# A non-local block on one core: four stage buffers in place of six

## The chip, the cores and the metric

The kernel runs on one core of a Trainium2 chip. A core has a matmul engine (TensorE, PE in the profile), three engines for element-wise work (VectorE, ScalarE and GpSimd: DVE, ACT and POOL), and SyncE (SP), which here issues the transfers between HBM and the on-chip memory SBUF. The five run their own instruction streams and meet at semaphores. The metric is the device time of one execution in microseconds (us), lower is better.

## The reference

x has 2 images of 256 channels and 80 x 80 = 6400 positions in float32. Per image:

```python
g_x = _proj(x, g_w, g_b).reshape(b, CI, n).transpose(0, 2, 1)
theta_x = _proj(x, theta_w, theta_b).reshape(b, CI, n).transpose(0, 2, 1)
phi_x = _proj(x, phi_w, phi_b).reshape(b, CI, n)
f = jnp.einsum('bnc,bcm->bnm', theta_x, phi_x)
f_div_C = jax.nn.softmax(f, axis=1)
y = jnp.einsum('bnm,bmc->bnc', f_div_C, g_x)
y = y.transpose(0, 2, 1).reshape(b, CI, h, w)
W_y = _proj(y, W_w, W_b)
return W_y + x
```

`_proj` is a 1 x 1 convolution with bias; CI is 128, n is 6400. The softmax runs over the first of the two position axes, so each column m of the 6400 x 6400 matrix is normalised by itself.

## The kernel before

**Tiling.** The positions m are taken in 50 tiles of 128 (TILES), for each image in turn; tile T has period T, T from 0 to 99, and two more periods drain the pipeline. In period T TensorE multiplies phi of tile T with theta of all 6400 positions, in 7 steps of up to 1024 columns, each of three matmul passes (the operands are split into a high and a low part, so that fast passes reach float32). VectorE moves each step out of its PSUM pair with a running maximum (L675). One period later ScalarE takes the exponentials and rounds them to the high part, GpSimd makes the low part (L571), and one more period later TensorE multiplies them with g, and VectorE adds the products into `y_sum` (L687; L685 for the first tile of an image).

**Theta.** Ahead of the periods of an image, theta of all positions is projected from x: `STRIPS` = 8 strips of 800 columns, each of two blocks of `HALF` = 400. TensorE does four matmuls a strip (L480), then raises `pair_filled`; ScalarE (L559) and VectorE (L714) take the result out. For image 0, tile 0 is projected between strips 3 and 4.

**Output.** In period 52 image 0 is finished beside the periods of image 1. For each strip of 800 columns TensorE multiplies `y_sum` with the output weights (L422, two halves of the 256 channels, one PSUM pair each), and VectorE adds bias and x in place (L635), two instructions a strip. Strips 0 and 1 stand ahead of step 0, strips 2 and 3 ahead of steps 1 and 2, strips 4 and 5 ahead of step 3, 6 ahead of step 4 (behind the projection of a tile, L406 and L409), 7 ahead of step 5. Image 1 is finished the same way in the last period, each strip as soon as its columns of `y_sum` are complete.

**Stage buffers.** All x for theta, all x that is added to the output, and all outputs pass through `stage`, STAGES = 6 buffers of 400 columns (two channel halves, 400 KB each) used in turn: buffer u % STAGES for the u-th use. SyncE issues all of these transfers in one order that is written out in the code:

- `load_theta(b, i)` loads block i; from the STAGES-th on it waits until `pair_filled` says that the strip STAGES blocks earlier has been multiplied.
- `load_residual(b, i)` loads block i of x again for the output, once the store that last used its buffer has landed (`stage_out`).
- `output(b)`, for block i: wait at even i until both adds of the strip are done, store block i, and for image 0 then `load_residual(0, i - 1 + STAGES)`.

For image 1 four strips of x do not go through `stage` but through `spare`, which lies in the scores of tile 98 and is free by then: `spare_of` gives them strips STAGES // 2 to STAGES // 2 + 3, so strips 3 to 6. Strips 0 to 2 are loaded ahead into the six stage buffers, and strip 7 is loaded into two of them again once their outputs are stored. The tiles' own x (`x_tile`, L286) goes through the same queue.

Of the kernel before, what the change touches and what calls it, by code (L numbers as in the profile page):

```python
# [5 lines left out]
def build_non_local_block(nc, x, g_wT, g_b, theta_wT, theta_b, phi_wT, phi_b, out_wT, out_b, out):  # L6
# [17 lines left out]
    B, C, H, W = x.shape  # L24
# [16 lines left out]
    HALF = 400  # L41
    STRIP = 2 * HALF
    STRIPS = N // STRIP
    STAGES = 6
    BLOCKS = N // HALF

    xf = x.rearrange("b (k p) h w -> b p k (h w)", p=P)
# [3 lines left out]
    with ctx:  # L51
        def sb(name, shape, dt=f32):
            return ctx.enter_context(nc.sbuf_tensor(name, shape, dt))

        def sem(name):
            return ctx.enter_context(nc.semaphore(name))
# [16 lines left out]
        probs_lo = sb("probs_lo", [P, N], f32r)  # L73
        stage = sb("stage", [P, STAGES, KC, HALF])
        x_tile = [sb(f"x_tile{i}", [P, KC, P]) for i in range(2)]
# [21 lines left out]
        x_tile_in = [sem(f"x_tile_in{i}") for i in range(2)]  # L97
        stage_in = [sem(f"stage_in{i}") for i in range(STAGES)]
        stage_out = [sem(f"stage_out{i}") for i in range(STAGES)]
        spare_in = [sem(f"spare_in{i}") for i in range(N // (KC * STRIP))]  # L100
# [118 lines left out]
        def output_use(b, j, o):  # L219

            T = (b + 1) * TILES + 2
            if b < B - 1:
                ahead = next(i for i in range(STEPS) if strips_ahead(i) > j)
                return use(T, ahead, extra(T)) - HB * (strips_ahead(ahead) - j) + o

            return period_base(LAST + 1, extra(LAST)) - 1 + HB * j + o
# [34 lines left out]
        def output_stage(b, i):  # L261
            return BLOCKS * (2 + b) + i - 2 * SPARES * (b == B - 1 and i >= STAGES + 2 * SPARES)

        SPARES = N // (KC * STRIP)
# [3 lines left out]
        def spare_of(b, j):  # L270
            n = j - STAGES // 2
            return n if b == B - 1 and 0 <= n < SPARES else None

        assert B == 2 and BLOCKS % 2 == 0 and STAGES % 2 == 0

# [3 lines left out]
        def _(sp):  # L279
# [24 lines left out]
            def load_residual(b, i):  # L304
                u = output_stage(b, i)
                if stores_before(u):

                    sp.wait_ge(stage_out[u % STAGES], stores_before(u))
                else:

                    sp.wait_ge(pair_filled, theta_use(B - 1, (BLOCKS + i - STAGES) // 2) + 1)
                load_stage(b, i, u)
# [11 lines left out]
            def output(b):  # L324

                for i in range(BLOCKS - 2 * (b == B - 1)):

                    if i % 2 == 0:
                        sp.wait_ge(pair_drained, output_use(b, i // 2, HB - 1) + 1)
                    n = spare_of(b, i // 2)  # L330
                    if n is None:
                        s = output_stage(b, i) % STAGES
                        sp.dma_start(outf[b, :, :, i * HALF:(i + 1) * HALF], stage[:, s, :, :]
                                     ).then_inc(stage_out[s], 16)
                    elif i % 2 == 0:
                        sp.dma_start(outf[b, :, :, i * HALF:i * HALF + STRIP], spare[n][:, :, :]
                                     ).then_inc(spare_out, 16)
                    if b < B - 1 and i >= 1 and i - 1 + STAGES < BLOCKS:
                        load_residual(b, i - 1 + STAGES)
                    if b == B - 1 and STAGES <= i < STAGES + 2:  # L340

                        load_residual(b, i + 2 * SPARES)

# [19 lines left out]
            for t in (3, 4):  # L363
                load_tile(1, t, t % 2)
            output(0)
            load_tile(1, 5, 1)
            for t in range(6, TILES):
                load_tile(1, t, t % 2)
            for i in range(STAGES):
                load_residual(1, i)  # L370
            load_spares()
            output(1)

            s = output_stage(B - 1, BLOCKS - 2) % STAGES
# [374 lines left out]
```

## Time and profile before

| | |
|---|---|
| median of three runs | 1914.1 us (1913.99 to 1915.1) |
| the profiled execution | 1913.66 us, its span 1911.9 us |
| TensorE busy | 1896.1 us, 99% |
| VectorE busy | 1654.8 us, 87% |
| GpSimd busy | 1537.1 us, 80% |
| ScalarE busy | 1291.8 us, 68% |
| chain of work that ended last | TensorE 97%, DMA 1%, VectorE 1% |
| transfers | 29 GB/s over the span, in three stretches: start, middle and end |

Times inside the trace count from the start of the span. A wait is put down to what ended it. The queue of SyncE is shown as SPq; a row with xN stands for N instructions that followed each other.

### The profile page before, as it was taken

The numbers are of one execution on the slowest core, as the hardware profiler recorded it, in microseconds if no ns is written. First come the engines' busy times: TensorE is split into PE (matmuls) and PEld (weight loads), VectorE is DVE, ScalarE is ACT, GpSimd is POOL, SyncE is SP. The second block draws the span as 40 slices with busy tenths as digits, with TensorE's granted clock in tenths as the row PEclk, the third lists the DMA queues.
The fourth block names the chain that finished last, engine by engine and source line by source line (L and its number), as shares of the span: only waits on it lengthen the run. The fifth ranks groups of instructions, "written<-read, shape, count | busy, mean of one in ns | idle before, by whom it ended". The sixth has DMA issues, their size and how long they took to land.

```text
span 1911.9 us, 23654 instructions
## 1 busy us (share of the span) xinstructions
PE 1896.1 (99%) x8856; PEld 1561.0 (82%) x8856; DVE 1654.8 (87%) x2550; ACT 1291.8 (68%) x918; POOL 1537.1 (80%) x603
## 2 busy tenths in 40 slices
PE   8999999999999999999999999999999999999998
PEld 5888888888888888888777888888888888888885
DVE  4888888888888888888688888888888888888887
ACT  2777777677677677677555767767767767767762
POOL 0888888888888888888466888888888888888883
PEclk9999999999999999999999999999999999999999
DMA  6000000000000000000443000000000000000106
GB/s 212 9 9 7 9 9 6 9 7 9 9 6 9 9 6 9 9 6 9 142 141 96 7 9 6 9 9 6 9 9 7 9 9 7 9 9 6 61 1 223
DMA packets 52784, 54.53 MB, mean 29 GB/s; under 512 B 3520, under 2 KB 50624, under 8 KB 52672
## 3 DMA queue, kind: packets, MB, share of 16 engines
q1 hardware_dynamic: 51136, 52.44, 8.6%
q8 instruction: 71, 1.16, 0.3%
q10 hardware_dynamic: 1536, 0.59, 0.1%
q14 instruction: 41, 0.34, 0.1%
HBM read 39.91 MB, written 13.11 MB: 28 GB/s over the span
## 4 chain that ended last, share of the span: by engine, by line
PE 97%; DMA 1%; DVE 1%; ACT 0%; SPq 0%; issue 0%; DVEq 0%
PE y_pair L397 44%; PE pair L397 44%; PE pair L480 2%; PE pair L409 2%; PE pair L406 2%; PE pair L422 2%; DMA out_dram<-stage 1%; ACT scores L533 0%; DVE scores L675 0%; DMA stage<-in_x_dram 0%; DMA w_theta<-in_theta_wT_dram 0%; DVE y_sum L687 0%; DVE stage L635 0%; DVE probs_lo L644 0%; DVE theta_lo L714 0%
## 5 line engine op out<-in xcount | busy, mean ns | idle before, releaser
L571 POOL TENSOR_TENSOR probs_lo<-scores,probs_hi 128x2048 fp32r<-128x2048 f32 (+2 forms) x399 | 1453.2, 3669 | 100.0 <-ACT probs_hi L508 100.0
L675 DVE TENSOR_SCALAR_CACHE_REDUCE scores<-pair 128x1024 f32<-128x1024 f32 (+1 forms) x700 | 776.4, 1109 | 125.1 <-PE pair L397 66.3
L508 ACT ACTIVATE probs_hi<-scores 128x2048 fp32r<-128x2048 f32 (+2 forms) x400 | 615.2, 1539 | 324.6 <-PE y_pair L397 321.5
L687 DVE TENSOR_TENSOR y_sum<-y_pair,y_sum 128x1024 f32<-128x1024 f32 (+1 forms) x686 | 761.2, 1110 | 79.8 <-PE y_pair L397 3.9
L533 ACT ACTIVATE scores<-scores,neg_max 128x6400 f32<-128x6400 f32 x100 | 565.9, 5659 | 4.1 <-DVE neg_max L698 4.1
L397 PE MATMUL pair<-theta_hi,phi_lo 128*128 128x512 f32 (+1 forms) x1300 | 409.5, 390 | 3.2 <-DVE scores L675 2.4
L397 PE MATMUL y_pair<-probs_hi,g_lo 128*128 128x512 f32 (+1 forms) x1300 | 400.9, 383 | 3.1 <-DVE y_sum L687 2.4
L397 PE MATMUL pair<-theta_lo,phi_hi 128*128 128x512 f32 (+1 forms) x1300 | 400.0, 383 | 0.0
L397 PE MATMUL y_pair<-probs_lo,g_hi 128*128 128x512 f32 (+1 forms) x1300 | 398.8, 382 | 0.0
L397 PE MATMUL y_pair<-probs_hi,g_hi 128*128 128x512 f32 (+1 forms) x1300 | 398.6, 382 | 0.0
L397 PE MATMUL pair<-theta_hi,phi_hi 128*128 128x512 f32 (+1 forms) x1300 | 398.3, 381 | 0.0
L397 PEld LDWEIGHTS y_pair<-probs_hi,g_lo 128*128 128x128 f32 x1300 | 244.0, 188 | 53.2 <-issue 3.2
L397 PEld LDWEIGHTS pair<-theta_lo,phi_hi 128*128 128x128 f32 x1300 | 244.0, 188 | 52.4
L397 PEld LDWEIGHTS pair<-theta_hi,phi_hi 128*128 128x128 f32 x1300 | 244.0, 188 | 49.2
L397 PEld LDWEIGHTS y_pair<-probs_lo,g_hi 128*128 128x128 f32 x1300 | 244.4, 188 | 48.0
L397 PEld LDWEIGHTS y_pair<-probs_hi,g_hi 128*128 128x128 f32 x1300 | 244.5, 188 | 47.9
L397 PEld LDWEIGHTS pair<-theta_hi,phi_lo 128*128 128x128 f32 x1300 | 230.1, 189 | 44.5 <-DVE scores L675 4.8
L577 POOL TENSOR_TENSOR phi_lo<-phi_full,phi_hi 128x128 fp32r<-128x128 f32 x100 | 45.8, 458 | 236.3 <-ACT phi_hi L511 236.3
L520 ACT ACTIVATE g_scaled<-g_full,inv_sum 128x128 f32<-128x128 f32 x100 | 40.5, 405 | 147.4 <-DVE inv_sum L650 147.4
L511 ACT ACTIVATE phi_hi<-phi_full 128x128 fp32r<-128x128 f32 x100 | 31.1, 311 | 73.2 <-DVE phi_full L614 73.2
L406 PEld LDWEIGHTS pair<-x_tile,w_phi 128*128 128x128 f32 x396 | 59.3, 190 | 8.7 <-DVE scores L675 0.4
L409 PE MATMUL pair<-w_g,x_tile 128*128 128x128 f32 x396 | 60.4, 275 | 0.0
(32 smaller groups left out, 596.3 us busy)
## 6 DMA issues: line engine op xcount, KB each, us to landing
stage<-in_x_dram SPq DMA_DIRECT2D x56, 400.0 KB, 4.2
x_tile<-in_x_dram SPq DMA_DIRECT2D x100, 128.0 KB, 2.2
out_dram<-stage SPq DMA_DIRECT2D x24, 400.0 KB, 3.9
scores<-in_x_dram SPq DMA_DIRECT2D x4, 800.0 KB, 5.3
out_dram<-scores SPq DMA_DIRECT2D x4, 800.0 KB, 4.0
w_theta<-in_theta_wT_dram ACTq DMA_DIRECT2D x1, 128.0 KB, 4.3
w_phi<-in_phi_wT_dram ACTq DMA_DIRECT2D x1, 128.0 KB, 5.7
w_g<-in_g_wT_dram ACTq DMA_DIRECT2D x1, 128.0 KB, 6.2
```

Of the source, the lines that this page charges most:

```text
L397: last = nc.tensor.matmul(into[:, at - start(j):at - start(j) + width], stationary[:, :], moving[:, at:at + width], start=i == 0, stop=i = ...
L406: nc.tensor.matmul(into[:, 0:P], w_phi[:, k, :], x_tile[par][:, k, :], start=k == 0, stop=k == KC - 1)
L409: last = nc.tensor.matmul(into[:, BANK:BANK + CI], x_tile[par][:, k, :], w_g[:, k, :], start=k == 0, stop=k == KC - 1)
L422: last = nc.tensor.matmul(halves[n % 2][:, h, :], w_out[:, o * P:(o + 1) * P], y_sum[:, at:at + HALF], start=True, stop=True)
L480: last = nc.tensor.matmul(halves[n % 2][:, h, :], w_theta[:, k, :], stage[:, u % STAGES, k, :], start=k == 0, stop=k == KC - 1)
L508: nc.scalar.activation(chunk(probs_hi, k), chunk(scores[q], k), ACT.Copy).then_inc(hi_ready, 1)
L520: nc.scalar.activation(g_scaled[:, :], g_full[q][:, :], ACT.Copy, scale=inv_sum[q][:, :])
L533: nc.scalar.activation(scores[q][:, :], scores[q][:, :], ACT.Exp, bias=neg_max[q][:, :], accum_out=row_sum[q][:, :]).then_inc(exp_done, 1)
L571: nc.gpsimd.tensor_tensor(probs_lo[:, columns], scores[q][:, columns], probs_hi[:, columns].bitcast(f32), ALU.subtract).then_inc(lo_ready, 1)
L577: nc.gpsimd.tensor_tensor(phi_lo[par][:, :], phi_full[:, :], phi_hi[par][:, :].bitcast(f32), ALU.subtract).then_inc(phi_ready, 1)
L675: nc.vector.tensor_scalar(columns_of(scores[par], j), pair[step_buffer(T, par, j)][:, 0:end(j) - start(j)], 0.0, None, ALU.add, ALU.max, a ...
L687: made = nc.vector.tensor_tensor(columns_of(y_sum, j), products_of, columns_of(y_sum, j), ALU.add)
```

## The change

`STAGES` goes from 6 to 4. Every rule above follows from it: four blocks of x are loaded ahead, a block's buffer is the one of four blocks earlier, and the spares hold strips 2 to 5 of image 1. Strips 6 and 7 of image 1 then both need to be loaded into stage buffers during its output, so the second edit lets four blocks through, i from 4 to 7, where two went before.

```diff
@@ -41,7 +41,7 @@
     HALF = 400
     STRIP = 2 * HALF
     STRIPS = N // STRIP
-    STAGES = 6
+    STAGES = 4
     BLOCKS = N // HALF
 
@@ -337,7 +337,7 @@
                                      ).then_inc(spare_out, 16)
                     if b < B - 1 and i >= 1 and i - 1 + STAGES < BLOCKS:
                         load_residual(b, i - 1 + STAGES)
-                    if b == B - 1 and STAGES <= i < STAGES + 2:
+                    if b == B - 1 and STAGES <= i < BLOCKS - 2 * SPARES:
 
                         load_residual(b, i + 2 * SPARES)
```

TensorE, ScalarE and GpSimd have the same instructions in the same order. On SyncE's queue, the start of the program before:

```order
L290 DMA stage<-in_x_dram 128x2x400 x2
L286 DMA x_tile<-in_x_dram 128x2x128 x2
L290 DMA stage<-in_x_dram 128x2x400 x4
L290 DMA stage<-in_x_dram 128x2x400 [waits pair_filled] x16
L286 DMA x_tile<-in_x_dram 128x2x128 [waits phi_ready] x51
```

and now:

```order
L290 DMA stage<-in_x_dram 128x2x400 x2
L286 DMA x_tile<-in_x_dram 128x2x128 x2
L290 DMA stage<-in_x_dram 128x2x400 x2
L290 DMA stage<-in_x_dram 128x2x400 [waits pair_filled] x16
L286 DMA x_tile<-in_x_dram 128x2x128 [waits phi_ready] x51
```

Two loads fewer go out without a wait; the 16 that wait each wait for a strip that is one nearer to the one they serve.

The start of the output of image 0, SyncE's queue, before (`stage_out2` is the landing of a store from buffer 2, which held block 0):

```order
L333 DMA out_dram<-stage 128x2x400 [waits pair_drained]
L333 DMA out_dram<-stage 128x2x400
L290 DMA stage<-in_x_dram 128x2x400 [waits stage_out2]
L333 DMA out_dram<-stage 128x2x400 [waits pair_drained]
L290 DMA stage<-in_x_dram 128x2x400 [waits stage_out3]
L333 DMA out_dram<-stage 128x2x400
L290 DMA stage<-in_x_dram 128x2x400 [waits stage_out4]
```

and now:

```order
L333 DMA out_dram<-stage 128x2x400 [waits pair_drained]
L333 DMA out_dram<-stage 128x2x400
L290 DMA stage<-in_x_dram 128x2x400 [waits stage_out0]
L333 DMA out_dram<-stage 128x2x400 [waits pair_drained]
L290 DMA stage<-in_x_dram 128x2x400 [waits stage_out1]
L333 DMA out_dram<-stage 128x2x400
L290 DMA stage<-in_x_dram 128x2x400 [waits stage_out2]
```

The pattern is the same, and the first load still waits for the store of block 0 and the second for that of block 1. But before they bring blocks 6 and 7, and now blocks 4 and 5; two more such loads stand at the loop's end, 12 in place of 10.

The output of image 1, from the loads ahead of it to its last stores, SyncE's queue, as a difference:

```order
-L290 DMA stage<-in_x_dram 128x2x400 x6
+L290 DMA stage<-in_x_dram 128x2x400 x4
 L321 DMA scores<-in_x_dram 128x2x800 x4
-L333 DMA out_dram<-stage 128x2x400 x6
+L333 DMA out_dram<-stage 128x2x400 x4
 L336 DMA out_dram<-scores 128x2x800
 L290 DMA stage<-in_x_dram 128x2x400 x2
-L336 DMA out_dram<-scores 128x2x800 x3
+L336 DMA out_dram<-scores 128x2x800
+L290 DMA stage<-in_x_dram 128x2x400 x2
+L336 DMA out_dram<-scores 128x2x800 x2
+L333 DMA out_dram<-stage 128x2x400 x2
```

Two loads moved from ahead of the output into it, and the spares' stores moved ahead of the last stores from `stage`. VectorE's adds change operands accordingly, not in number or place.

## Rows read from the trace of the kernel before

**Rows 1.** The page, the chain that ended last, shares by engine.
```profile
PE 97%; DMA 1%; DVE 1%; ACT 0%; SPq 0%; issue 0%; DVEq 0%
```

**Rows 2.** Waits, whole program: who waited for whom: us in total, times, longest.
```profile
SPq L290 <- DMA out_dram<-stage: 15.9, 10, 2.3
...
DVE stage L635 <- DMA stage<-in_x_dram: 0.8, 1, 0.8
...
PEld pair L480 <- DMA stage<-in_x_dram: 0.6, 2, 0.3
```

**Rows 3.** Timeline, first theta: start, us, engine, line, operation, xcount [idle before <-what ended it].
```profile
5.03 13.99 PE L480 MATMUL pair<-stage,w_theta 128*128 128x400 f32 x32 [5.03 <-DMA w_theta<-in_theta_wT_dram]
...
10.78 0.93 ACT L559 ACTIVATE theta_hi<-pair,bias_theta 128x800 fp32r<-128x800 f32 x1 [3.99 <-PE pair L480]
...
13.69 0.93 ACT L559 ACTIVATE theta_hi<-pair,bias_theta 128x800 fp32r<-128x800 f32 x1 [1.98 <-PE pair L480]
...
19.06 0.93 ACT L559 ACTIVATE theta_hi<-pair,bias_theta 128x800 fp32r<-128x800 f32 x1 [1.76 <-PE pair L480]
...
19.75 10.91 PE L480 MATMUL pair<-stage,w_theta 128*128 128x400 f32 x32
...
22.64 0.93 ACT L559 ACTIVATE theta_hi<-pair,bias_theta 128x800 fp32r<-128x800 f32 x1 [2.65 <-PE pair L480]
...
30.70 0.93 ACT L559 ACTIVATE theta_hi<-pair,bias_theta 128x800 fp32r<-128x800 f32 x1 [1.76 <-PE pair L480]
```

**Rows 4.** Line 290, ten loads issued from 19 to 32 us, issue to landing.
```profile
DMA to landing us min/median/max: 3.1/3.5/4.0
```

**Rows 5.** Timeline, second theta: ScalarE on the first and the last strip.
```profile
922.37 0.93 ACT L559 ACTIVATE theta_hi<-pair,bias_theta 128x800 fp32r<-128x800 f32 x1 [1.36 <-PE pair L480]
...
941.18 0.93 ACT L559 ACTIVATE theta_hi<-pair,bias_theta 128x800 fp32r<-128x800 f32 x1 [1.76 <-PE pair L480]
```

**Rows 6.** Line 290, 16 loads issued from 922 to 942 us, issue to landing.
```profile
DMA to landing us min/median/max: 3.2/3.9/5.2
```

**Rows 7.** Timeline, output of image 0: one load and VectorE's adds.
```profile
984.62 0.38 SPq L290 DMA_DIRECT2D stage<-in_x_dram  x1
...
987.14 1.05 DVE L635 SCALAR_TENSOR_TENSOR stage<-pair,bias_out,stage 128x800 f32<-128x800 f32 x1 [0.22 <-PE pair L422]
...
988.39 1.05 DVE L635 SCALAR_TENSOR_TENSOR stage<-pair,bias_out,stage 128x800 f32<-128x800 f32 x1 [0.20 <-PE pair L422]
...
994.00 1.05 DVE L635 SCALAR_TENSOR_TENSOR stage<-pair,bias_out,stage 128x800 f32<-128x800 f32 x1 [0.19 <-PE pair L422]
...
999.61 1.05 DVE L635 SCALAR_TENSOR_TENSOR stage<-pair,bias_out,stage 128x800 f32<-128x800 f32 x1 [0.20 <-PE pair L422]
...
1001.44 2.13 DVE L635 SCALAR_TENSOR_TENSOR stage<-pair,bias_out,stage 128x800 f32<-128x800 f32 x2 [0.79 <-DMA stage<-in_x_dram]
...
1009.21 1.05 DVE L635 SCALAR_TENSOR_TENSOR stage<-pair,bias_out,stage 128x800 f32<-128x800 f32 x1 [0.19 <-PE pair L422]
...
1014.84 1.05 DVE L635 SCALAR_TENSOR_TENSOR stage<-pair,bias_out,stage 128x800 f32<-128x800 f32 x1 [0.20 <-PE pair L422]
```

**Rows 8.** Line 290, issue to landing: issued at 983.5, at 984.6, eight later ones.
```profile
DMA to landing us min/median/max: 3.6/3.6/3.6
...
DMA to landing us min/median/max: 5.2/5.2/5.2
...
DMA to landing us min/median/max: 4.3/4.7/4.9
```

**Rows 9.** Image 1: spare loads; strips 2 and 7 (timeline); landing of strip 7's reloads.
```profile
1863.53 7.87 SPq L321 DMA_DIRECT2D scores<-in_x_dram  x4
...
1890.48 1.05 DVE L635 SCALAR_TENSOR_TENSOR stage<-pair,bias_out,stage 128x800 f32<-128x800 f32 x1 [0.19 <-PE pair L422]
...
1906.20 1.05 DVE L635 SCALAR_TENSOR_TENSOR stage<-pair,bias_out,stage 128x800 f32<-128x800 f32 x1 [0.59 <-PE pair L422]
...
DMA to landing us min/median/max: 5.1/5.4/5.6
```

## The prediction

> **What bounds the kernel now.** First the chain that ended last and the waits. The chain is TensorE's for 97% of the span [rows 1], so what delays TensorE by 1 us delays the end by about 1 us, unless it later meets slack, and the chain leaves hardly any. Stage buffers appear in the waits in two ways: TensorE and VectorE waited for a load of x only 0.6 and 0.8 us in all [rows 2], so with six buffers loads are hidden; but the queue that issues them waits for stores of the outputs ten times, 15.9 us [rows 2]. Loads are therefore held by buffers, and only their lead over the consumer hides it. The question is whether the lead is still longer than a reload when there are four buffers (two strips) and not six (three). Three stretches use them: the two theta projections and the output of image 0. The output of image 1 has four spares beside them.
>
> **First theta projection.** A strip of 800 columns is two buffers. TensorE signals a strip (ScalarE's L559 starts at that moment), its two buffers are free, and the two loads for a later strip are issued at once. Undisturbed, a strip takes 2.69 us: the signals at 22.64 and 30.70 are three strips apart [rows 3]. From a strip's first matmul to its signal it is 2.89 (19.75 to 22.64 [rows 3]). A load lands 3.1 to 4.0 us after its issue [rows 4]; the low end, 3.2, belongs to the first of each pair, the upper to the second. The second is wanted only half a strip (1.34) after the first, at 3.2 + 1.34 = 4.5 after the first was issued; it lands at about 0.4 + 3.8 = 4.2, so the first of a pair decides.
>
> With six buffers the loop from one use of a pair to the next may last three strips, 8.1 us. It needs 2.89 + 3.2 = 6.1 and fits. With four it may last two strips, 5.4, and does not: 0.75 us is lost at every second strip. From the rows: the loads for strip 2, which went out in advance, now wait for the signal of strip 0 at 10.78 and land at 14.0; strip 2 starts then and signals at 16.9. One interval of 2.69 after 13.69 that signal stood at 16.4: +0.5. Strip 3 needs the loads of 13.69, at 16.9, and signals at 19.8 (19.06 before [rows 3]): +0.8. Then tile 0 is projected, as before 0.7 us between signal and next start (19.06 to 19.75), and strip 4 starts at 20.5; its loads were issued at 16.9 and have landed at 20.1. Strip 4 signals at 23.4, strip 5 at 26.1. Strip 6 needs loads issued at 23.4, lands 26.6, signals 29.5; strip 7 needs those of 26.1, lands 29.3, signals 32.2 in place of 30.70. **+1.5 us.** Bounds: with 3.1 for a load 1.1; with 3.6 (a load beside stores [rows 8]) 2.7. The first product follows strip 7 on TensorE, so nothing hides it.
>
> **Second theta projection.** Strips signal from 922.37 to 941.18, seven intervals of 2.69 [rows 5], and blocks 4 and 5 are now issued at 922.37 and not in advance. Loads land in 3.2 to 5.2 [rows 6]. No projection lies between, so the loss comes three times, at strips 2, 4 and 6: 2.89 + 3.3 - 5.38 = 0.8 each, **+2.5 us**. Bounds: 2.1 with 3.2, and 4.9 if loads take 3.6 and one of them has the 5.2 of the slowest on top, which six buffers covered and four don't.
>
> **Output of image 0.** Here the residual x is loaded into a buffer, VectorE adds the output projection in place (two instructions of 1.05 a strip), and the buffer is stored; the next load waits for that store. SyncE's order is, for strip j done at D(j): store block 2j, one load, store block 2j+1, one load. With six buffers the load right after store 2j is for strip j+2; with four it is the second half of strip j+1, the very next one. That wait is new. Behind it on VectorE are the copies and maxima that drain the PSUM pairs (L675, L685), and TensorE needs a drained pair to go on, so it is on the path.
>
> D before, start of the last add plus its time [rows 7]: D2 = 989.44, D3 = 995.05, D4 = 1000.66, D5 = 1003.57, D6 = 1010.26, D7 = 1015.89. A strip alone in its step takes 5.61, strip 5 follows strip 4 within one step in 2.91, strip 6 with the projection of a tile in its step takes 6.69.
> After: strips 0 and 1 have their x already. The loads of 983.5 [rows 8] and 984.62 [rows 7] go out at the same moments, behind the same stores, but now bring strip 2 and not strip 3. The later one took 5.2 [rows 8] and lands at 989.8; VectorE wanted it at 987.14 [rows 7]. It then does both adds at once, 2.13 (as at 1001.44, after the one such wait there is [rows 7]), D2 = 992.0: +2.5.
> From there strip j+1 waits for the load issued 0.45 after D(j). With 3.6 to landing (one load behind two stores that have nearly drained [rows 8]) it is there at D + 4.1, and D(j+1) = D(j) + 4.1 + 2.15 = D(j) + 6.25. Against 5.61 that is +0.65 for strips 3, 4 and 7. Strip 5 had only 2.91: 6.25 - 2.91 = +3.35. Strip 6 wants its x 4.4 after D5 (its first add comes 1.24 before its last, as 987.14 before 988.39) and TensorE needs 6.69 anyway: 0. Sum 2.5 + 3 x 0.65 + 3.35 = 7.8, and 0.2 since the first of two adds that now run together is later than the second; **+8.0 us**. Bounds: if a load behind one store comes in 3.2, as in the theta stretch, the loop is 5.8 and the sum 6.2; if it takes the 4.7 that the later reloads took here [rows 8], with two other transfers ahead of each, the loop is 7.35, the sum 12.6 (strip 6 then also waits). I take 3.6, since with four buffers fewer transfers are in flight and the queue is nearly empty when D comes.
>
> **Output of image 1.** Strips 0 and 1 now use buffers, 2 to 5 the spares, 6 and 7 reloaded buffers. The reloads for strip 6 can go when strip 2 is done, at 1890.48 + 1.05 = 1891.5, the ones for strip 7 at 1895.6 to 1896.6, at the time of the two reloads of before, which took 5.1 and 5.6 [rows 9]. Strip 6 wants its x at about 1903, strip 7 at 1906.20 [rows 9]; 6 and 4 us of cover. The four spares are asked for from 1863.53 on [rows 9] by the same waits as before, over 20 us ahead of the first strip that uses one. The last stores follow the last adds as before; ahead of them go two of 400 KB in place of one of 800. Nothing, with 0.3 either way. The two loads fewer ahead of strips (after the first theta, before both outputs) are issued many us before their use: nothing.
>
> **Sum.** The profiled execution is 1913.66 (its span 1911.9 and 1.8 around it), 0.4 under the median of 1914.1. 1.5 + 2.5 + 8.0 = 12.0, so 1925.7 beside the profiled run and 1926.1 beside the median: **1926**. All low bounds give 1.1 + 2.1 + 6.2 = 9.4 (1923), all high ones 2.7 + 4.9 + 12.6 = 20.2 (1934).
>
> **Rivals.** (a) No change: a reload fits under two strips. For that a load must land within 5.38 - 2.89 = 2.5 us of its issue in the theta stretches, and within 4.4 - 0.45 = 3.9 of it at the output, with the pairs 0, 1 and 4, 5 still to pay. No 400 KB load in rows 4, 6 or 8 came under 3.1. It would give 1914. Two pages of the Trainium skill stand on this side: "Trainium Kernel Development and Optimization" (Best Practices) recommends double buffering to overlap transfers, which two strips in turn are; and "DMA: Bandwidth & Descriptors" (Specifications, Bandwidth) has about 0.6 us to the first byte on this path and 341 GB/s at 1 MB, by which I estimate 1.8 us for 400 KB, and so 1914. The trace does not agree: 3.1 at the least. Chance 4%.
> (b) The output's wait is absorbed and only the projections' 4.0 us stay: 1918. For it: strips 3 and 4 lose only 0.65 each. Against: strip 5 had 2.9 us and strip 2 needs a load that is seen to land 2.6 too late. 5%.
> (c) The waits slow the matmuls after them. The first strip of the program, after 5 us of idle TensorE, took from 5.03 to 10.78, 2.9 more than the 2.89 of a later one [rows 3]. If the waits of 2.5 and 3.4 us ahead of strips 2 and 5 each bring that back, 5.8 more: 1932. Against: the intervals of rows 3 and 5 show no other slow strip, though none stood behind a wait of that length. "TensorE: Matmul & The Clock Gate" of the Trainium skill (Part 1) describes that the array falls to half rate when idle. 7%.
> (d) Faster: four buffers keep fewer transfers in flight, so each lands sooner. If reloads at the output came within 3.3 us of D, the one wait of VectorE there (0.8 at 1001.44 [rows 2, 7]) would go and, with nothing lost in the projections, the kernel ends 0.8 earlier, 1913.3; by more than 0.2% it could only be faster if the queue's other waits were on the path too. It decides at 2.5 us a load, as (a). 1%.
> The forecast as worked out has the remaining 83%.
>
> **How the numbers follow.** 0.2% is 3.8 us, about the least that runs of this kernel tell from no change. Slower by more: forecast, (c) and nearly all of (b): 94%. Within: (a) and the low edge of (b): 5%. Faster: 1%. The range reaches from a little below the sum of low bounds, where one term fails by a third, to (c): 1920 to 1932.
>
> **What would show it.** Right: signals of the two theta stretches alternate between 2.7 and about 3.5 and end 1.5 and 2.5 later; TensorE waits there for loads; VectorE's adds wait for loads at strips 2, 3, 4, 5 and 7, the first for 2.6 us; D7 moves from 1015.9 to about 1028 on the trace's own scale, 8 more than the shift that the projections bring. Wrong: loads under 2.5 us; adds of strip 3 at once after 992; slow matmuls behind a wait; a wait of the adds of strips 6 or 7 near the end.

## The result

The changed kernel takes 1934.84 us (median of 4 runs, 1933.42 to 1938.35), the one before 1914.05 (1913.49 to 1915.1): 1.0107 times the time, interval 1.0095 to 1.0119. It is slower by 20.8 us. The forecast was 1926, the range 1920 to 1932: the direction was right, the size was not, and the time lies outside the range.

### The profile page after: what moved, and what is told of

Same layout as the page of the kernel before. It is cut to its first block, busy times and chain, and to the rows that moved or that the text cites. A ratio compares the mean times of both kernels' runs of the same rounds, so it can differ in the third digit from the quotient of the medians.

```text
span 1932.7 us, 23653 instructions
## 1 busy us (share of the span) xinstructions
PE 1902.4 (98%) x8856; PEld 1563.2 (81%) x8856; DVE 1653.6 (86%) x2550; ACT 1291.8 (67%) x918; POOL 1536.7 (80%) x603
## 4 chain that ended last, share of the span: by engine, by line
PE 96%; DMA 2%; DVE 1%; ACT 0%; issue 0%; SPq 0%; DVEq 0%
PE y_pair L397 44%; PE pair L397 44%; PE pair L409 2%; PE pair L406 2%; DMA stage<-in_x_dram 2%; PE pair L480 2%; PE pair L422 2%; DVE stage L635 0%; ACT scores L533 0%; DVE scores L675 0%; DMA w_theta<-in_theta_wT_dram 0%; DVE y_sum L687 0%; DMA out_dram<-stage 0%; DVE probs_lo L644 0%; SPq L333 0%
## 5 line engine op out<-in xcount | busy, mean ns | idle before, releaser
L397 PE MATMUL pair<-theta_hi,phi_lo 128*128 128x512 f32 (+1 forms) x1300 | 410.6, 391 | 11.6 <-DVE stage L635 8.5
```

Source lines behind the costliest of these rows:

```text
L397: last = nc.tensor.matmul(into[:, at - start(j):at - start(j) + width], stationary[:, :], moving[:, at:at + width], start=i == 0, stop=i = ...
```

## The profile after

The page's chain and the longest waits that have to do with a stage buffer (line, waited for, us in total, times, longest), of the changed kernel:

```profile
PE 96%; DMA 2%; DVE 1%; ACT 0%; issue 0%; SPq 0%; DVEq 0%
```

```profile
PEld pair L397 <- DVE stage L635: 12.0, 6, 4.4
DVE stage L635 <- DMA stage<-in_x_dram: 11.6, 4, 4.8
...
PE pair L397 <- DVE stage L635: 8.5, 3, 3.8
...
PE pair L480 <- DMA stage<-in_x_dram: 4.3, 5, 1.6
```

VectorE's adds now wait 11.6 us for x (0.8 in [rows 2]), and TensorE waits behind them. The queue of SyncE waits less for stores (9.2 us, 15.9 in [rows 2]) and more for VectorE (50.8 us, 34.1 before):

```profile
SPq L333 <- DVE stage L635: 50.8, 10, 12.0
...
SPq L290 <- DMA out_dram<-stage: 9.2, 7, 2.4
```

**Theta.** ScalarE on strips 4, 6 and 7 of the first projection and 0, 2, 4, 6 and 7 of the second, from the timeline of the changed kernel:

```profile
23.52 0.93 ACT L559 ACTIVATE theta_hi<-pair,bias_theta 128x800 fp32r<-128x800 f32 x1 [2.65 <-PE pair L480]
...
29.86 0.93 ACT L559 ACTIVATE theta_hi<-pair,bias_theta 128x800 fp32r<-128x800 f32 x1 [2.59 <-PE pair L480]
32.60 0.93 ACT L559 ACTIVATE theta_hi<-pair,bias_theta 128x800 fp32r<-128x800 f32 x1 [1.81 <-PE pair L480]
...
924.31 0.93 ACT L559 ACTIVATE theta_hi<-pair,bias_theta 128x800 fp32r<-128x800 f32 x1 [1.36 <-PE pair L480]
...
930.66 0.93 ACT L559 ACTIVATE theta_hi<-pair,bias_theta 128x800 fp32r<-128x800 f32 x1 [2.74 <-PE pair L480]
...
936.94 0.93 ACT L559 ACTIVATE theta_hi<-pair,bias_theta 128x800 fp32r<-128x800 f32 x1 [2.67 <-PE pair L480]
...
944.21 0.93 ACT L559 ACTIVATE theta_hi<-pair,bias_theta 128x800 fp32r<-128x800 f32 x1 [3.56 <-PE pair L480]
946.89 0.93 ACT L559 ACTIVATE theta_hi<-pair,bias_theta 128x800 fp32r<-128x800 f32 x1 [1.76 <-PE pair L480]
```

The first projection ends 32.60 - 30.70 = 1.90 us later than in [rows 3]. The second lasts 946.89 - 924.31 = 22.58 in place of the 18.81 of [rows 5]: 3.77 more. A two-strip loop takes 6.3 us (23.52 to 29.86, 924.31 to 930.66, 930.66 to 936.94) and once 7.3, where the load issued at 936.9 took 4.2 us.

**Output of image 0.** VectorE's adds of strips 2 to 7:

```profile
995.72 2.01 DVE L635 SCALAR_TENSOR_TENSOR stage<-pair,bias_out,stage 128x800 f32<-128x800 f32 x2 [3.06 <-DMA stage<-in_x_dram]
...
1004.15 1.05 DVE L635 SCALAR_TENSOR_TENSOR stage<-pair,bias_out,stage 128x800 f32<-128x800 f32 x1 [0.19 <-PE pair L422]
...
1009.88 2.01 DVE L635 SCALAR_TENSOR_TENSOR stage<-pair,bias_out,stage 128x800 f32<-128x800 f32 x2 [1.50 <-DMA stage<-in_x_dram]
...
1016.64 2.01 DVE L635 SCALAR_TENSOR_TENSOR stage<-pair,bias_out,stage 128x800 f32<-128x800 f32 x2 [4.76 <-DMA stage<-in_x_dram]
...
1025.76 1.05 DVE L635 SCALAR_TENSOR_TENSOR stage<-pair,bias_out,stage 128x800 f32<-128x800 f32 x1 [0.20 <-PE pair L422]
...
1032.20 2.01 DVE L635 SCALAR_TENSOR_TENSOR stage<-pair,bias_out,stage 128x800 f32<-128x800 f32 x2 [2.29 <-DMA stage<-in_x_dram]
```

Ends of strips, as in the prediction, D2 to D7: 997.73, 1005.20, 1011.89, 1018.65, 1026.81, 1034.21. The waits stand at strips 2, 4, 5 and 7. Next TensorE in the timeline, behind the wait of strip 2 and behind that of strip 7, and then the granted clock of a stretch without a wait before it and of the stretches behind the waits of strips 2, 5 and 7 (columns: us, TensorE busy, clock, DMA share, GB/s):

```profile
996.83 1.22 PE L397 MATMUL pair<-theta_hi,phi_lo 128*128 128x512 f32 x2 [2.74 <-DVE stage L635]
997.85 1.05 PE L397 MATMUL pair<-theta_lo,phi_hi 128*128 128x512 f32 x2
998.70 1.05 PE L397 MATMUL pair<-theta_hi,phi_hi 128*128 128x512 f32 x2
999.55 0.94 PE L397 MATMUL y_pair<-probs_hi,g_lo 128*128 128x512 f32 x2
1000.33 0.63 PE L397 MATMUL y_pair<-probs_lo,g_hi 128*128 128x512 f32 x2
...
1033.30 0.73 PE L397 MATMUL pair<-theta_hi,phi_lo 128*128 128x512 f32 x2 [1.97 <-DVE stage L635]
1033.88 0.63 PE L397 MATMUL pair<-theta_lo,phi_hi 128*128 128x512 f32 x2
1034.34 1.02 PE L397 MATMUL pair<-theta_hi,phi_hi 128*128 128x512 f32 x2
```

```profile
988.00:994.00 6.00, 6.00 (x22) 1.00 0.89 289
997.00:1000.00 3.00, 3.00 (x8) 0.50 0.47 143
...
1018.00:1020.50 2.50, 2.50 (x7) 0.50 0.40 138
1034.50:1037.00 2.50, 2.50 (x8) 0.50 0.76 269
```

After the waits of strips 2, 5 and 7 the granted clock is 0.50, the 1.2 GHz level, and a pair of 512-column matmuls takes 1.05 us and not 0.62. In the trace of before the granted clock never fell in this stretch; one part of it (columns: us, PE, PEld, DVE, ACT, POOL busy, clock, DMA share, GB/s):

```profile
984.00:989.60 5.60, 5.60 (x22) 3.68 (x21) 4.56 (x5) 1.27 (x3) 3.05 (x2) 1.00 0.93 294
```

**Where the 20.8 us are**, from the two traces:

| stretch | forecast | measured |
|---|---|---|
| first theta projection | 1.5 | 1.9 |
| second theta projection | 2.5 | 3.8 |
| output of image 0, D0 to D7 | 8.0 | 12.6 |
| half clock behind strip 7 | 0 | 1.9 |
| from the last add to the last store's landing | 0 | 0.6 |

The 12.6 is D7's way from 1015.89 to 1034.21, 18.3, less the 5.7 that the stretch starts later (D0, the end of strip 0, from 980.92 to 986.64). It holds the half clock behind strips 2 and 5; only what came behind strip 7 has a line of its own.

## Experiments

All kernels are built from one source in which the number of buffers in turn is set for each stretch: for the two projections, for the output of image 0 and for the output of image 1, `slot(u)` in place of `u % STAGES`. With 4, 4, 4 it issues what the changed kernel issues, with 6, 6, 6 what the one before does. The kernel before was timed again beside each group of runs: medians of 1914.5 to 1915.9 us, single executions from 1913.3 to 1920.4. The ratios below go by these. A difference from the changed kernel is one between groups, and uncertain by 1 to 2 us.

### One stretch at a time

```diff
     STAGES = 6
+    THETA_STAGES, OUT_STAGES, LAST_STAGES = 4, 6, 6
...
+        def slot(u):
+            return u % (THETA_STAGES if u < 2 * BLOCKS else OUT_STAGES if u < 3 * BLOCKS else LAST_STAGES)
```

and the same with 6, 4, 6 and with 6, 6, 4.

> Four buffers in turn for the two theta projections alone, six for both outputs. Theory (the three stretches are separate, and each pays because a pair of buffers comes back too late): the last signal of the first theta stretch 1.9 us later than before, that of the second 3.8 later on top, nothing after it: 5.7 us over before, about 1919.8. Rival (the two theta stretches only look late, and most of it is met again by slack before the output): under 2 us over before. Rival (the projections also spoil the output behind them): 8 us or more.

> Four buffers for the output of image 0 alone, six for both theta projections and the output of image 1. Theory: the waits of VectorE for x at strips 2, 4, 5 and 7 and the slow matmuls behind three of them come back unchanged, 14.5 us over before, about 1928.6. My working on record for this stretch, 8.0, would give 1922. Rival (the long waits come from the theta stretches running late into it): clearly less than 12.

> Four buffers for the output of image 1 alone (spares for strips 2 to 5), six elsewhere. Theory: VectorE's adds are not late, but the last stores stand behind two more reloads and land 0.4 to 0.6 us later, 1914.6. Rival (as on record): within 0.3 of before.

Measured: four buffers in the projections alone 1920.56 us, ratio 1.0030 (1.0019 to 1.0041); in the output of image 0 alone 1928.01, ratio 1.0066 (1.0054 to 1.0079); in the output of image 1 alone 1914.96, ratio 1.0002 (0.9993 to 1.0011). The three costs sum to 0.98%, and the changed kernel, with all three, is at 1.07%. They add up within their intervals, so each stretch pays for itself; the tail's is too small to be told from nothing. In the second of these the profile has the waits and the half clock of the changed kernel again (D0 to D7 13.3 us longer than before) with both projections as before, so the output does not suffer from what comes ahead of it.

### Freeing a block sooner in the projections

```diff
+                if before and before[-1] < 2 * BLOCKS and before[-1] % 2 == 0:
+                    sp.wait_ge(first_block_read, before[-1] // 2 + 1)
...
+                        if h == 0:
+                            last.then_inc(first_block_read, 1)
                     last.then_inc(pair_filled, 1)
```

> Four buffers for the two theta projections as in the first experiment, six elsewhere, but TensorE tells SyncE after each block of 400 columns that its buffer is free, not after the strip of two. Theory (the loop of 2.89 + 3.2 us against the 5.38 of two strips is the whole cost): the first block's loop falls to about 1.55 + 3.2 = 4.8 and nothing is left, 1914 to 1915. Rival (four buffers are too few for the rate of the transfers themselves): still some 3 us or more over before, 1917 to 1920.

Measured: 1916.9 us, ratio 1.0010 (1.0002 to 1.0019), against 1.0030 for the same buffers freed by strips. The first projection of its profile ends at:

```profile
28.23 0.93 ACT L569 ACTIVATE theta_hi<-pair,bias_theta 128x800 fp32r<-128x800 f32 x1 [2.12 <-PE pair L488]
30.91 0.93 ACT L569 ACTIVATE theta_hi<-pair,bias_theta 128x800 fp32r<-128x800 f32 x1 [1.76 <-PE pair L488]
```

30.91, 0.2 behind [rows 3]. So about two thirds of the cost (0.20 of 0.30%) was the length of the loop, as forecast, and neither statement of the expectation holds in full: about 2 us stay. In the profiled execution, one of the slower ones (1919.49 us), the second projection took 20.4 us against the 18.8 of [rows 5]; some of its strips still waited for a load. A further 4 us of that execution arose in the output of image 0, with its six buffers, behind a wait for strip 5 of 3.28 us; this is part of the spread that the kernel before has too. How the 2 us of the median divide between the two was not settled.

### The half clock

> The kernel before, with seven waits put into TensorE's stream in periods 58, 62, 66, 70, 74, 78 and 82, each until one, two or three small loads into an unused stage buffer have landed one after the other; no theta or output work is near. Idle times of about 2.1, 2.2, 3.2, 4.2, 5.3, 6.4 and 8.5 us are expected. Theory (a TensorE that has waited longer than some 2.5 us works at half rate for about 3 us after it): behind the pauses from 3.2 us up, pairs of 512-column matmuls take 1.05 and not 0.62 us for a few us, at 1.3 to 1.9 us a time, and behind those of 2.1 they do not, or not always. Rival (the slow matmuls of the output come from the transfers or from VectorE beside them): all matmuls behind all pauses take 0.62.

Six buffers everywhere, and small loads between the key tiles of image 1 for which TensorE waits at its second step:

```diff
+        PAUSES = {58: (8,), 62: (128,), 66: (400,), 70: (8, 8), 74: (400, 8), 78: (400, 400), 82: (400, 400, 8)}
...
+                        if isinstance(T, int) and T in PAUSES and j == PAUSE_STEP:
+                            pe.wait_ge(pause_in, pauses_before(T, len(PAUSES[T])))
```

Four of the pauses, with TensorE's matmuls behind them (timeline), and the granted clock in the 4 to 6 us that contain them (columns: us, PE, PEld, DVE, ACT, POOL busy, clock, DMA share, GB/s):

```profile
1118.72 0.73 PE L417 MATMUL y_pair<-probs_hi,g_lo 128*128 128x512 f32 x2 [1.86 <-DMA stage<-in_x_dram]
...
1193.31 0.87 PE L417 MATMUL y_pair<-probs_hi,g_lo 128*128 128x512 f32 x2 [2.27 <-DMA stage<-in_x_dram]
...
1270.77 0.73 PE L417 MATMUL y_pair<-probs_hi,g_lo 128*128 128x512 f32 x2 [3.53 <-DMA stage<-in_x_dram]
...
1272.26 1.05 PE L417 MATMUL pair<-theta_hi,phi_lo 128*128 128x512 f32 x2
...
1592.61 1.22 PE L417 MATMUL y_pair<-probs_hi,g_lo 128*128 128x512 f32 x2 [8.47 <-DMA stage<-in_x_dram]
```

```profile
1118.00:1122.00 4.00, 3.28 (x14) 2.74 (x15) 1.57 (x4) 2.88 (x3) 3.37 (x2) 1.00 0.14 34
1193.00:1197.00 4.00, 3.69 (x10) 2.87 (x11) 1.07 (x1) 2.05 (x3) 3.34 (x2) 0.59 0.07 19
1270.00:1275.00 5.00, 4.23 (x13) 3.39 (x14) 1.22 (x1) 1.24 (x3) 3.04 (x2) 0.73 0.06 18
...
1592.00:1597.00 5.00, 4.39 (x11) 3.52 (x12) 1.23 (x1) 0.00 (x0) 0.00 (x0) 0.55 0.12 26
```

One execution, 1964.0 us, some 50 over before. The seven waits sum to 31.5 us. Behind the one of 1.86 us the clock stayed at 1.00; with each of the six from 2.27 to 8.47 it fell to half, while the DMA engines were nearly idle (share 0.01 to 0.12) and no output work was near. That rules out the output's transfers and VectorE's adds as the cause. Behind the pause of 3.53 us the first three pairs of matmuls still ran at full rate and the fall came 1.5 us after TensorE had resumed, at 1272.26; in the longer pauses it came before their end. (VectorE's wait for strip 5 of the output was 3.8 us in this execution and brought the half clock too.) The 19 us that the waits do not account for are of the size of these slow stretches and that wait.

Then the reverse, TensorE kept busy in the changed kernel:

```diff
+        FILLERS = {1: 10, 3: 15, 5: 8}
...
+                    if T == TILES + 2 and j in FILLERS:
+                        pe.wait_ge(y_added, (T - 2) * STEPS + j - 1)
+                        for _ in range(FILLERS[j]):
+                            nc.tensor.matmul(y_pair[y_buffer(par, j)][:, 0:BANK], phi_hi[par][:, :],
+                                             theta_hi[:, 0:BANK], start=True, stop=True)
                     if own:
                         await_pair(use(T, j, e))
```

> The changed kernel, with 10, 15 and 8 useless 512-column matmuls (about 2.3, 3.5 and 1.8 us) put where TensorE waits for VectorE's late adds of strips 2, 5 and 7 in the output of image 0; they write PSUM that the next product overwrites. No transfer and no wait is touched. Theory (TensorE falls to half rate because it was idle, and that is 4 us of the result): no pair of 512-column matmuls behind the three waits takes 1.05 us, and the kernel is about 4 us faster than the changed one, 1930.8. Rival (the matmuls are slow because transfers or VectorE run beside them): they stay slow, 1934.8 or a little more. Rival 2 (the half rate is real but lies under waits for the next load anyway): matmuls fast, time within 1 us of 1934.8.

Measured: 1930.32 us, ratio 1.0078 (1.0066 to 1.0090), 4.5 us below the changed kernel, whose interval it does not touch. Behind strip 2's wait:

```profile
993.69 2.22 PE L445 MATMUL y_pair<-theta_hi,phi_hi 128*128 128x512 f32 x9
998.01 0.73 PE L404 MATMUL pair<-theta_hi,phi_lo 128*128 128x512 f32 x2 [2.09 <-DVE stage L647]
998.58 0.62 PE L404 MATMUL pair<-theta_lo,phi_hi 128*128 128x512 f32 x2
```

```profile
994.00:1000.00 6.00, 3.91 (x18) 2.89 (x17) 2.31 (x3) 0.00 (x0) 0.54 (x1) 1.00 0.66 221
1016.00:1022.00 6.00, 5.66 (x30) 4.49 (x29) 3.95 (x5) 0.00 (x0) 0.00 (x0) 1.00 0.76 245
1030.00:1038.00 8.00, 8.00 (x39) 6.53 (x38) 5.78 (x10) 1.95 (x3) 5.15 (x2) 1.00 0.49 164
```

VectorE still waits for x (14.2 us in this execution), the transfers are the same, and the clock is 1.00 throughout. Both rivals fall: the half clock comes from TensorE's idleness, and it is worth about 4.5 of the 20.8 us.

### Where the output's load loses its time

```diff
-                    if b < B - 1 and i >= 1 and i - 1 + OUT_STAGES < BLOCKS:
-                        load_residual(b, i - 1 + OUT_STAGES)
+                    if b < B - 1 and i % 2 == 1:
+                        for n in range(i - 1 + OUT_STAGES, min(i + 1 + OUT_STAGES, BLOCKS)):
+                            load_residual(b, n)
```

> The changed kernel with one thing moved on SyncE's queue in the output of image 0: the load of the second half of strip j+1 stands ahead of the wait for strip j-1's adds to be read by the next store, that is, both reloads of a strip follow the two stores whose buffers they take. Theory (a good part of the stall is that this load stands in the queue behind the wait for VectorE, not that its buffer is taken): strip 5 and the single strips wait less, 6 to 8 us off the changed kernel, 1927 to 1929. Rival (the store-load round trip through four buffers is what takes the time): within 2 us of 1934.8.

Here both blocks of strip j+2 are loaded right behind the two stores of strip j. Measured: 1930.9 us, ratio 1.0076 (1.0063 to 1.0089), 3.9 below the changed kernel and 2 to 4 short of the theory. In its profile D0 to D7 is 1.2 us shorter, and the half clock comes once, behind strip 5, though for longer (1014.9 to 1021.7); behind strip 7 there is none, 1.9 us less. The load that no longer stands behind the wait goes out early, but both loads and both stores of a strip now run together, and the loop is 6.9 us where the clock is full.

```diff
+                    if b < B - 1 and i >= 2 and i % 2 == 0 and i - 1 + OUT_STAGES < BLOCKS:
+                        load_residual(b, i - 1 + OUT_STAGES)
                     n = spare_of(b, i // 2)
...
-                    if b < B - 1 and i >= 1 and i - 1 + OUT_STAGES < BLOCKS:
+                    if b < B - 1 and i >= 1 and i - 1 + OUT_STAGES < BLOCKS and i % 2 == 1:
                         load_residual(b, i - 1 + OUT_STAGES)
```

> The changed kernel, and when strip j is done SyncE issues the load that strip j+1 waits for ahead of the store of strip j's first block, not behind it. Theory (that store, 0.4 us to issue and then ahead in the same rings, makes the load land 4.6 us after D(j) and not 3.3): each of strips 2, 3, 4, 5 and 7 starts 1.0 to 1.3 us sooner, about 5 us off, more if the waits get short enough to keep TensorE at full rate, 1926 to 1930. Rival (the load is slow because reads and writes share HBM, whatever their order): within 1.5 us of 1934.8.

Measured: 1932.01 us, ratio 1.0085 (1.0072 to 1.0098). The load went out first and still landed 4.8 us after its issue at 1003.1, behind a load issued 1.4 earlier (which took 3.2), with the stores following 0.4 later. The theory's 3.3 is wrong. What the median gained, 2.8 us, is nearer to the rival's bound than to the theory, its interval touches that of the changed kernel, and the half clock came twice and not three times, which is part of it.

> The changed kernel with every store of image 0 cut to its first 16 of 400 columns, so that this part of the output is missing; the order, the waits and the loads stay. Theory (loads take 4.2 us and not 3.2 after D(j) because a full store runs ahead of them): the deciding loads land 3.1 to 3.4 us after their issue, the buffers come free 0.5 us sooner, a strip's loop falls from 6.8 to about 5.8, TensorE's waits stay under 2.5 us, and the kernel is 8 to 10 us faster than the changed one, 1925 to 1927. Rival (the load is slow after any gap, whatever the store's size): loads at 4 us still, 1933.

```diff
-                        sp.dma_start(outf[b, :, :, i * HALF:(i + 1) * HALF], stage[:, s, :, :]
+                        width = HALF if b else 16
+                        sp.dma_start(outf[b, :, :, i * HALF:i * HALF + width], stage[:, s, :, 0:width]
```

Measured: 1927.37 us (two runs), ratio 1.0059 (1.0040 to 1.0077), 7.5 below the changed kernel. The loads that strips 3 to 7 wait for, issue to landing, at 998.2 and at 1027.3 in the changed kernel (those between took 4.1 to 4.2) and then, of this kernel, those at 995.7, at 1007.9 and at 1014.1 (the one between, at 1001.7, took 3.6):

```profile
DMA to landing us min/median/max: 4.2/4.2/4.2
...
DMA to landing us min/median/max: 4.9/4.9/4.9
```

```profile
DMA to landing us min/median/max: 3.4/3.4/3.4
...
DMA to landing us min/median/max: 3.7/3.7/3.7
...
DMA to landing us min/median/max: 3.6/3.6/3.6
```

So about 0.6 us of each such load goes with the full stores, and the 3.6 of the prediction is what a load takes here with hardly a store before it. Between the theory and the rival: the loads fall, though not to 3.1 to 3.4, and the loop falls from 6.7 us to between 6.0 and 6.3 where the clock is full. Not all of the 7.5 us is the loads: TensorE's waits grew shorter with them, the longest still 3.25 us and not under 2.5, and the half clock came once, behind strip 5, and not three times.

### The edits together, and with six buffers

> Four buffers everywhere, with the three mendings together: blocks freed one by one in the theta projections, reloads ahead of the wait in the output of image 0, useless matmuls (9, 4 and 14) in TensorE's waits there. Theory (projections mended to nothing, full rate kept, the store-load round trip stays): about 10 to 12 us over before, nearly all in the output of image 0, 1925. Rival (the three overlap and the output's wait shrinks to what was forecast, 8): 1922 or less.

The edits of three kernels above (blocks freed one by one, early loads, fillers) together, on four buffers everywhere, and with fillers for the shorter waits:

```diff
-        FILLERS = {1: 10, 3: 15, 5: 8}
+        FILLERS = {1: 9, 2: 4, 3: 14}
```

Measured: 1930.04 us, ratio 1.0074 (1.0059 to 1.0089). The first projection ended 0.2 us later than before, the second lasted 2.6 us longer, the output took 45.6 us from D0 to D7 (35.0 before, 47.6 changed). This is worse than the sum of the parts: with the loads early, every strip of the output took 6.9 to 7.0 us, waits and all. What is left is the round trip store, load, add through four buffers, as the theory said, but longer than it said.

> The kernel before, six buffers, with both reloads of a strip of the output of image 0 moved ahead of the wait for the next strip. Theory (before, one of these loads was late because it stood behind such a wait): the only wait of VectorE for x, 0.8 us at strip 5, goes, and the kernel ends 0.5 to 0.8 us earlier, 1913.4, less than the runs can tell. Rival (the round trip of store and load takes the time with six buffers too): no change, or a little slower.

```diff
-    THETA_STAGES, OUT_STAGES, LAST_STAGES = 4, 4, 4
+    THETA_STAGES, OUT_STAGES, LAST_STAGES = 6, 6, 6
```

The kernel with early loads, set to six buffers: 1918.55 us beside 1915.87, ratio 1.0015 (1.0006 to 1.0023), slower. In its profile VectorE's wait at strip 5 is 2.9 us, and the half clock stands behind it:

```profile
1003.70 2.01 DVE L641 SCALAR_TENSOR_TENSOR stage<-pair,bias_out,stage 128x800 f32<-128x800 f32 x2 [2.94 <-DMA stage<-in_x_dram]
```

The theory's wait of nothing did not come. That the move made this wait longer is not shown, though: it is 0.8 us in the trace of before, but 1.5 to 3.8 us in others with six buffers in this stretch and the loads in their old order.

> The kernel before, six buffers, with four useless 512-column matmuls (0.9 us) where TensorE waits for strip 5 in the output of image 0. In the profile of before that wait is 0.8 us; in four of this study's runs with six buffers in this stretch it was 1.6 to 3.8, and TensorE then ran at half rate for a few us. Theory (part of the spread of before, 1913.3 to 1920.4, is this wait and the half rate behind it): the quick runs stay at 1913.5 to 1914, the slow ones come down by 1.5 us, and the median falls by 0.5 to 1. Rival (the spread is the transfers' own): no difference, or 0.2 slower.

Six buffers, the queue's order as before, and only fillers ahead of the strip that waits there:

```diff
+        FILLERS = {3: 4}
```

1915.06 us beside 1914.51, ratio 0.9999 (0.9990 to 1.0008): no difference that can be told. No version here beats the kernel before.

## Why the prediction was right and wrong

**What bounds the kernel, and that lost lead is paid in full.** Right. The delay at the end of a stretch is found unchanged at the start of the next (1.90 us at 32.60, 1.94 at 924.31; 5.71 at 946.89, 5.72 at D0), and the three stretches, each run alone, add up to the whole.

**First theta projection, 1.5.** Right in mechanism, small in size: 1.9. The load took the forecast 3.2 to 3.3, but the loop was 6.34, not 6.14: from landing to the strip's signal it is 3.09 us when TensorE has stood waiting, where I used the 2.89 of a strip that follows another at once.

**Second theta projection, 2.5.** Measured 3.8. The loops lasted 6.35, 6.28 and 7.27 us where the forecast has 6.19: twice the same 0.1 to 0.2, and once a load of 4.2 us, 1.1 over. The bound of 4.9 held it. The forecast took the usual load; four buffers pay for the worst.

**Output of image 0, 8.0.** Measured 12.6. Most of the order of events was right: waits at strips 2, 4, 5 and 7, and at strip 2 for the load issued after the second store (from D1 to D2 2.6 us more, forecast 2.5). The wait forecast at strip 3 did not come, since TensorE at half clock brought its product only after the load (with fillers it did come, 1.23 us). One term of the sum was too small, the load behind D. It took 4.1 to 4.2 us and at the last strip 4.9, where I took 3.6 from a load whose stores had nearly drained [rows 8]; it was the lowest price in that stretch and I argued that fewer transfers in flight would give it. With the short stores it did take 3.4 to 3.7: even those 3.6 need the store gone. The loop was 6.7 to 6.8 us where the clock was full (6.6 to 6.8 at every strip from D2 on in the run with fillers), not 6.25, and 7.4 at strip 7. That is 2.4 us over the forecast; the rest of the 12.6 is the clock.

**The clock, held a rival at 7%.** This is the step that failed most. Rival (c) named the two waits, of strips 2 and 5, and a price of 2.9 each; the slow matmuls came behind both and behind strip 7 as well. They were also one of the signs that the prediction named for being wrong. They cost less apiece: against the run with fillers strip 3 ended 0.9 us and strip 6 1.4 us further behind the strip ahead, and 1.9 us stood behind strip 7; 4.1 us in these traces, 4.5 by the medians. In the sum the clock was put at nothing. It should have been a term of the sum and not a rival: the same working that gave waits of 2.5 and 3.4 us of TensorE also said that nothing in [rows 3] or [rows 5] had stood behind such a wait, so there was no row for the price of zero, and the one strip with a long idle stretch ahead, the first, took 5.75 us and not 2.89. (The granted clock of that stretch stands in the trace of before as 1.00 all the same, in the line below with its columns as above, so that strip alone does not show what slowed it.) I let the absence of a case count as evidence. "TensorE: Matmul & The Clock Gate" of the Trainium skill (Part 1), which says that the array falls to half rate when it is idle and returns with activity, stood on that side; the trace after agrees, with a granted clock of 0.50 behind three waits.

```profile
5.00:7.00 2.00, 1.97 (x3) 1.18 (x4) 0.00 (x0) 1.49 (x2) 0.00 (x0) 1.00 0.94 270
```

**Output of image 1, 0.** VectorE's adds were on time as forecast. The last stores landed 3.5 us after the last add and not 2.85: 0.6, twice my bound of 0.3, too small to be seen in the run of this part alone. Two stores of 400 KB went out 1.2 to 1.7 us ahead of them; whether these are the reason was not tried.

**What was missing, added up.** 0.4 and 1.3 in the projections, 2.4 for the load behind D, 4.1 for the clock and 0.6 at the end make the 8.8 us between the forecast 12.0 and 20.8.

**The range.** The sum of high bounds was 20.2, and 20.8 was measured; the range was cut at 1932, the sum with rival (c), as if the high load price and the clock excluded each other. They do not: a longer load makes a longer wait.

**The rivals.** (a), no change: no load of 400 KB landed under 3.1 us in these stretches, so double buffering did not suffice. (b), the output absorbed: it costs 0.66% alone. (d): false, nothing got faster.

## What to carry to other kernels

Compare the number of buffers times the time per buffer with the whole loop (use, signal, store, load behind the store, landing to first use), with the price of a load taken in the same company as it will have. If the loop does not fit, TensorE's waits have a second price: behind every wait of 2.4 us or more in the middle of these kernels it worked at half clock, and behind some of 2.0 to 2.3 us, and that belongs in the sum as soon as a wait of such a size is forecast. Where a reload is late, freeing its buffer in smaller pieces gave back about two thirds of the cost in the projections; reordering the queue gave back much less, and with six buffers it did harm.

## What the runs showed that I had not expected

A load with other transfers around it is slow even when it is issued ahead of the stores: 4.8 us with a load 1.4 us before it and the stores behind it, 3.1 to 3.3 for the first load after a gap in the projections. And a kernel with enough buffers is not far from the edge: in executions with six buffers in the output, VectorE's wait for strip 5 was 0.8 us in one and 1.5 to 3.8 in others. The three of 2.9 to 3.8 us brought the half clock too; those of 1.5, 1.5 and 2.7 did not, so the statement in the expectation of the last run, that all of four did, is too strong. The one of 2.7:

```profile
1010.41 2.01 DVE L640 SCALAR_TENSOR_TENSOR stage<-pair,bias_out,stage 128x800 f32<-128x800 f32 x2 [2.73 <-DMA stage<-in_x_dram]
```

This is the kernel with four buffers in the projections and six in the outputs; TensorE waited 2.01 us there and kept the full clock. A single length of wait that decides cannot be read: 1.97 us of TensorE at strip 7 of the changed kernel was followed by half clock, 2.32 at strip 2 of the run with early loads and 2.09 in the run with fillers were not. Whether longer loads at such times come from outside this core was not tried.
